# Three masked graph-attention layers on one core: the per-stage row tiles go through memory instead of TensorE and ScalarE

## The diff under test

In layers 2 and 3 the row tiles no longer come from TensorE and ScalarE. SyncE stores the fp32 columns `row_cols` to a scratch row in memory, 4 bytes a piece, and loads it back twice, each time spread over 128 partitions. It does so after it has issued the load of a mask chunk that waits for tile 55 of the stage. The four fills and four copies of these stages go, and so do the two fills and copies for the late version in the first stage; the tiles 56 to 63 of that stage are all ScalarE's now, where half were VectorE's. Row maxima run 13 tiles ahead where they ran 9, and the last stage of a layer takes 13 maxima of the stage after next in its last 9 tiles. In the last stage of layer 1, ScalarE makes 40 scores where it made 16. In layers 2 and 3, outside their last stages, ScalarE copies the parts and the turned sums a tile later, and some steps of finishing a stage's rows are moved by one or two tiles. The number of VectorE tiles in a middle stage stays 23; their places change.

```diff
@@ -25,7 +25,8 @@
 HALF = 4
 PROBS = 3
 AHEAD0 = 71
-AHEAD = 9
+AHEAD = 13
+EARLY_CHUNKS = 57
...
-MAX_TILES = (2, 5, 7, 10, 13, 15, 19, 21, 24, 26, 31, 34, 37, 40, 43, 46, 49, 52, 55, 58, 60, 61, 63)
+MAX_TILES = (2, 5, 7, 10, 13, 15, 19, 21, 24, 26, 31, 34, 36, 39, 42, 45, 47, 50, 53, 55, 58, 61, 63)
...
@@ -71,14 +72,12 @@
             return True
         if L == LAYERS - 1 and s == NS - 1:
             return u < 2
-        if L == 0 and s == NS - 1:
-            return u % 4 == 0
-        if L == 0 and u >= TS // 2:
+        if L == 0 and s < NS - 1 and u >= TS // 2:
             return u % 2 == 0
         if L > 0 and s == 0 and SB <= u < 5 * SB:
             return u % 4 != 2
         if L > 0 and s == 0 and u >= 5 * SB:
-            return u % 2 == 0
+            return u % 2 == 0 or u >= SPLIT
         if L > 0 and 0 < s < NS - 1:
             return u not in MAX_TILES
         return u % 8 not in (2, 5, 7)
...
-    TURN_AT = (1, 3)
+    def turn_at(L, s):
+        return (1, 3) if L == 0 or s == NS - 1 else (1, 4)
...
-    ELU_AT, SQUARE_AT = 9, 17
+    ELU_AT, SQUARE_AT = (9, 11, 11), (17, 17, 17)
+
+
+    def rows_by_dma(S):
+        return S >= NS
+
+    def rows_before(S):
+        return max(0, S - NS)
...
         if s == NS - 1:
             if L == LAYERS - 1:
                 return []
-            if u >= TS - AHEAD:
-                return [(S + 2, u - TS + AHEAD)]
+            if u > LAST_FIRST:
+                return [(S + 2, n) for n in range(AHEAD) if LAST_FIRST + 1 + n * (TS - LAST_FIRST - 1) // AHEAD == u]
             return [(S + 1, n) for n in range(SPLIT) if 6 + n * 7 // 8 == u]
...
-        first = [(S + 1, n) for n in range(AHEAD, 53)] + [(S, n) for n in range(SPLIT, TS)]
-        jobs = first + [(S + 1, n) for n in range(53, TS)]
+        first = [(S + 1, n) for n in range(AHEAD, EARLY_CHUNKS)] + [(S, n) for n in range(SPLIT, TS)]
+        jobs = first + [(S + 1, n) for n in range(EARLY_CHUNKS, TS)]
...
         mask_dram = nc.dram_tensor("mask_bytes", [CH, P, SB * W], I8, kind="Internal")
+        row_dram = nc.dram_tensor("row_scratch", [2, 2, W], F32, kind="Internal")
...
+
+            def rows_from_columns(S):
+                v, n = version(S, True), rows_before(S)
+                sp.wait_ge(prep_done, v + 1)
+                if n > 0:
+                    sp.wait_ge(s1_in, 16 * n)
+                    sp.wait_ge(r2_in, 16 * n)
+                sp.dma_start(row_dram[n % 2, :, :].rearrange("q (b p) -> p q b", p=P), row_cols[:, :, :],
+                             allow_slow_non_contiguous=True).then_inc(row_stored, 16)
+                sp.wait_ge(row_stored, 16 * (n + 1))
+                sp.wait_ge(relu_score, relus_to[TS * (S - 1) - 1])
+                sp.wait_ge(max_score, maxes_to[TS * (S - 1) + SPLIT - 1])
+                sp.dma_start(rows[:, S % 2, 0, :], row_dram[n % 2, 1:2, :].to_broadcast([P, W])).then_inc(s1_in, 16)
+                sp.dma_start(rows[:, v % 2, 1, :], row_dram[n % 2, 0:1, :].to_broadcast([P, W])).then_inc(r2_in, 16)
 
             for g in range(CH, 4 * CH):
                 held_by = before_of[g]
@@ -414,6 +436,8 @@
                     sp.wait_ge(stored[slot_of[at]], 16 * fills_of[at])
                 sp.dma_start(chunk(g).rearrange("p b w -> p (b w)"), mask_dram[at, :, :])\
                   .then_inc(chunk_in[slot_of[g]], 16)
+                if (g - SLOTS) % SB == SB - 2 and NS <= (g - SLOTS) // SB + 1 < NS * LAYERS:
+                    rows_from_columns((g - SLOTS) // SB + 1)
...
-                if jb < 4:
+                if jb < 4 and rows_by_dma(S):
+                    act.wait_ge(s1_in, 16 * (rows_before(S) + 1))
+                elif jb < 4:
                     act.wait_ge(fill_copied, fill_no[("s1", S, 1)] + 1)
                 act.activation(z(k), rows[:, S % 2, 0, :], ACT.Relu, bias=tb_col[:, lp, jb:jb + 1]).then_inc(relu_score, 1)
...
+                        lag = 1 if L == 0 or s == NS - 1 else 2
...
-                            if u == ELU_AT:
+                            if u - lag in turn_at(L, s) and not two_part(S - 1):
+                                copy_turned("turn", S - 1, turn_at(L, s).index(u - lag))
+                            if u == ELU_AT[L]:
                                 elu(S - 1)
-                            if u == SQUARE_AT:
+                            if u == SQUARE_AT[L]:
                                 square(S - 1)
...
                         if S < NS * LAYERS - 1:
-                            s1_at, r2_at = (S1_AT0, R2_AT0) if S < NS - 1 else (S1_AT, R2_AT)
-                            if u - 1 == PARTS_AT:
+                            if u - lag == PARTS_AT:
                                 copy_parts(version(S + 1, True))
-                            if u - 1 in s1_at:
-                                copy_s1(S + 1, s1_at.index(u - 1))
-                            if u - 1 in r2_at:
-                                copy_r2(version(S + 1, True), r2_at.index(u - 1))
+                            if not rows_by_dma(S + 1) and u - 1 in S1_AT0:
+                                copy_s1(S + 1, S1_AT0.index(u - 1))
+                            if not rows_by_dma(S + 1) and u - 1 in R2_AT0:
+                                copy_r2(version(S + 1, True), R2_AT0.index(u - 1))
...
                 dve.wait_ge(max_done, max_no[(S, n)])
+                stored_rows = rows_before(S) + (two_part(S) and not early)
+                if rows_by_dma(S) and stored_rows > 0:
+                    dve.wait_ge(row_stored, 16 * stored_rows)
...
-                if jb < 6 or split_of(S) <= jb < split_of(S) + 6:
+                if jb < 6 and rows_by_dma(S):
+                    dve.wait_ge(r2_in, 16 * (rows_before(S) + 1))
+                    dve.wait_ge(s1_in, 16 * (rows_before(S) + 1))
+                elif jb < 6:
                     dve.wait_ge(fill_copied, fill_no[("r2", v, 1)] + 1)
...
                 if L == 0:
                     return (6, 8, 10, 12, 14, 16, 18, 22, 24, 26, 28, 30)
-                return (6, 7, 9, 12, 14, 15, 20, 23, 25, 26, 28, 30)
+                return (8, 9, 11, 13, 15, 16, 20, 23, 25, 26, 28, 30)
...
                 into = z(k)
+                if jb == 0 or two_part(S) and jb == split_of(S):
+                    pe.wait_ge(fill_copied, fill_no[("parts", version_of(k))] + 1)
                 if by_relu(k):
-                    if k == SPLIT0:
-                        pe.wait_ge(fill_copied, fill_no[("parts", version(0))] + 1)
                     pe.wait_ge(relu_score, relus_to[k])
...
-                            if L > 0 and u in LATE_R2_AT:
-                                r2_fill(version(S), LATE_R2_AT.index(u))
...
-                            s1_at, r2_at = (S1_AT0, R2_AT0) if S < NS - 1 else (S1_AT, R2_AT)
                             if u == PARTS_AT:
                                 parts_fill(version(S + 1, True))
-                            if u in s1_at:
-                                s1_fill(S + 1, s1_at.index(u))
-                            if u in r2_at:
-                                r2_fill(version(S + 1, True), r2_at.index(u))
+                            if not rows_by_dma(S + 1) and u in S1_AT0:
+                                s1_fill(S + 1, S1_AT0.index(u))
+                            if not rows_by_dma(S + 1) and u in R2_AT0:
+                                r2_fill(version(S + 1, True), R2_AT0.index(u))
```

More of the change, by code:

```diff
@@ L115, in build @@
     S1_AT0, R2_AT0 = (58, 59), (60, 61)
-    S1_AT, R2_AT = (59, 60), (61, 62)
-    LATE_R2_AT = (49, 51)
     HSUM_AT = 40
@@ L120, in build @@
     COLUMNS_AT = 31
+    LAST_FIRST = 54
     LAST_TROW_AT = {33: 0, 35: 1, 36: 2}
-    ELU_AT, SQUARE_AT = 9, 17
+    ELU_AT, SQUARE_AT = (9, 11, 11), (17, 17, 17)
[3 more added lines that the diff above has]
+        return max(0, S - NS)
     def trow_at(u):
@@ L140, in build @@
             for u in range(TS):
-                if S > 0 and u in TURN_AT:
-                    count_fill(("turn", S - 1, TURN_AT.index(u)))
+                if S > 0 and u in turn_at(L, s):
+                    count_fill(("turn", S - 1, turn_at(L, s).index(u)))
                 if s == NS - 1 and L < LAYERS - 1 and trow_at(u):
@@ L151, in build @@
                         count_fill(("parts", version(S)))
-                    if L > 0 and u in LATE_R2_AT:
-                        count_fill(("r2", version(S), LATE_R2_AT.index(u)))
                 if S < NS * LAYERS - 1:
-                    s1_at, r2_at = (S1_AT0, R2_AT0) if S < NS - 1 else (S1_AT, R2_AT)
                     if u == PARTS_AT:
                         count_fill(("parts", version(S + 1, True)))
-                    if u in s1_at:
-                        count_fill(("s1", S + 1, s1_at.index(u)))
-                    if u in r2_at:
-                        count_fill(("r2", version(S + 1, True), r2_at.index(u)))
+                    if not rows_by_dma(S + 1) and u in S1_AT0:
+                        count_fill(("s1", S + 1, S1_AT0.index(u)))
```

(34 more changed lines are left out.)

## The program it belongs to

```python
# layers 1 to 3 (slopes 0.2, 0.2, 0.01); layer 1 takes its keys and values from another table
e = leaky_relu(s[:, None] + t[None, :], slope)      # s, t: one number per node
e = where(adj > 0, e, very_negative)
h_prime = softmax(e, axis=1) @ h
x = layernorm(x + elu(h_prime))
# layer 4
x = layernorm(x + relu((adj.T @ x) @ U.T / adj.sum(0)[:, None]))
```

## Baseline

| what | value |
|---|---|
| median of 3 runs | 3494.2 us (3491.78 to 3497.28) |
| profiled execution: its own time | 3494.83 us |
| its span, first to last instruction | 3493.0 us |
| TensorE busy | 3272.3 us (94%) |
| VectorE busy | 3118.4 us (89%) |
| ScalarE busy | 2969.7 us (85%) |
| row maximum on VectorE (line 796) | 1226 ns and an 82 ns read behind it, 1536 of them |
| VectorE score (line 876) | 1297 ns, 624 of them |
| ScalarE score (line 622) | 1118 ns, 912 of them |
| exponential (lines 633) | 1112 and 1109 ns, 1536 in all |

### Its profile

How to read it: one execution, slowest core, us unless ns; L and a number is a source line. 1 busy time by engine, 2 the same in 40 slices (tenths; PEclk the granted TensorE clock), 3 DMA queues, 4 the chain that set the end, 5 groups by cost and what they waited for, 6 DMA issues and landing times.

```text
span 3493.0 us, 86458 instructions
## 1 busy us (share of the span) xinstructions
PE 3272.3 (94%) x36772; PEld 1453.8 (42%) x36772; DVE 3118.4 (89%) x4924; ACT 2969.7 (85%) x2990; POOL 410.1 (12%) x414
## 2 busy tenths in 40 slices
PE   3899999999999898999999999899999999998998
PEld 2333333333333333444444443334444444444776
DVE  6989898898987999999999997999999999978887
ACT  1898778787887668999999999898999999987876
POOL 2001010010110431000000002510000000000233
PEclk8899999999999999999999999999999999999999
DMA  9998787787873111112112221111222222223763
GB/s 146 134 206 127 116 122 119 111 121 115 123 116 98 50 62 62 69 68 77 71 72 74 74 74 71 63 63 62 74 74 74 74 74 74 74 74 110 262 256 97
DMA packets 118083, 347.46 MB, mean 99 GB/s; under 512 B 15296, under 2 KB 84928, under 8 KB 84928
## 3 DMA queue, kind: packets, MB, share of 16 engines
q0 software_dynamic: 67584, 67.12, 21.0%
q1 hardware_dynamic: 45984, 270.62, 20.9%
q10 hardware_dynamic: 4128, 4.19, 0.6%
HBM read 474.02 MB, written 69.21 MB: 156 GB/s over the span
## 4 chain that ended last, share of the span: by engine, by line
PE 41%; issue 21%; ACT 19%; DVE 16%; POOL 2%; SPq 0%; DMA 0%; DVEq 0%; ACTq 0%; POOLq 0%
PE banks L1234 15%; ACT prob L633 14%; PE banks L1221 9%; DVE scrap L796 7%; PE banks L1242 5%; PE banks L1329 5%; ACT banks L622 4%; DVE banks L876 4%; PE banks L1209 3%; POOL e_small L529 1%; ACT rows L545 1%; PE banks L1155 1%; PE banks L1196 1%; DVE adj_f L1033 0%; PE banks L1117 0%
## 5 line engine op out<-in xcount | busy, mean ns | idle before, releaser
L796 DVE CUSTOM_DVE_ANT_0 scrap<-t_row,ring 128x1024 int8<-128x1024 f32 x1536 | 1824.0, 1226 | 12.1 <-ACT t_row L637 3.9
L1234 PE MATMUL banks<-prob,h_mem 128*64 128x512 f32 x6144 | 1625.8, 609 | 48.3 <-ACT prob L633 26.3
L633 ACT ACTIVATE prob<-banks,at_col 128x1024 f32<-128x1024 f32 x912 | 1014.2, 1112 | 156.5 <-PE banks L1221 151.2
L1221 PEld LDWEIGHTS banks<-big_diag,ring 128*64 128x64 fp8e4 x24576 | 762.8, 110 | 714.6 <-issue 446.3
L1221 PE MATMUL banks<-big_diag,ring 128*64 128x128 bf16 x24576 | 974.6, 222 | 73.3 <-DVE banks L876 72.7
L876 DVE SCALAR_TENSOR_TENSOR banks<-rows,nb_col 128x1024 f32<-128x1024 f32 x624 | 806.7, 1297 | 263.6 <-ACT prob L633 207.1
L622 ACT ACTIVATE banks<-rows,tb_col 128x1024 f32<-128x1024 f32 x912 | 1019.5, 1118 | 9.7
L633 ACT ACTIVATE prob<-banks,t_col 128x1024 f32<-128x1024 f32 x624 | 692.1, 1109 | 87.4 <-PE banks L1221 87.0
L1209 PEld LDWEIGHTS banks<-rows_sb,sel 3*128 3x128 bf16 x1824 | 85.5, 91 | 748.0 <-ACT banks L622 518.8
L1234 PEld LDWEIGHTS banks<-prob,h_mem 128*64 128x64 f32 x6144 | 308.0, 136 | 186.0 <-ACT prob L633 128.3
L1209 PE MATMUL banks<-rows_sb,sel 3*128 3x512 bf16 x1824 | 355.1, 386 | 5.3 <-ACT banks L622 4.2
(11 more groups left out here) (176 smaller groups left out, 986.2 us busy)
## 6 DMA issues: line engine op xcount, KB each, us to landing
ring<-mask_bytes SPq DMA_DIRECT2D x192, 1024.0 KB, 4.8
ring<-in_adj POOLq DMA_DIRECT2D x128, 512.0 KB, 12.4
mask_bytes<-ring SPq DMA_DIRECT2D x64, 1024.0 KB, 4.6
out_x<-x_cur SPq DMA_DIRECT2D x8, 256.0 KB, 3.7
prob<-in_L_gnn_a SPq DMA_DIRECT2D x6, 0.2 KB, 6.7
prob<-in_L_gnn_W SPq DMA_DIRECT2D x3, 16.0 KB, 6.6
h_mem<-in_L_gnn_entity_embs ACTq DMA_DIRECT2D x1, 0.2 KB, 13.4
x_cur<-in_x ACTq DMA_DIRECT2D x1, 0.2 KB, 24.8
```

The source lines that it names most:

```text
L633: act.activation(prob[:, k % PROBS, :], z(k), ACT.Exp, bias=shift[:, lp, jb:jb + 1]).then_inc(exp_done, 1)
L796: dve.tensor_tensor_reduce(scrap[:, no % 2, :], t_row[:, W * c:W * c + W], chunk(g)[:, b, :], 1.0, -3.0e38, ALU.subtract, ALU.max, part_ma ...
L1221: last = pe.matmul(into[F * i:F * i + F, P * b:P * b + P], edges8(g)[:, b, at:at + F], big_diag[:, :], start=False, stop=False, skip_group ...
L1234: last = pe.matmul(banks[F * h:F * h + F, 6, :], x_aug[:, jb, :], prob[:, k % PROBS, BANK * h:BANK * h + BANK], start=fresh, stop=False, s ...
```

## On the chip

The edit cost 1.0% of the run time.

The kernel became slower: 3529.11 us (median of 4 runs, 3524.72 to 3536.46) against 3495.53 us for the kernel before. The ratio is 1.010, with a 95% interval of 1.0080 to 1.0119.

The account below looks back on a forecast made before the run. ScalarE was taken to set the pace in layers 2 and 3's middle stages, VectorE close behind. Terms of -30, -8, -6, +3 and +3 us sum to -38 us: 3456 us, range 3425 to 3496.

Parts of the forecast that it names:

- the new path fits into its slack: Row path from about tile 53 to tile 62: 16.3 us of loads and store in 16.6 us, almost no slack.
- 3 us for late rows: At some turns between stages the rows come late; 3 us added to the forecast time in all.
- The rival that the prediction named: Store in 2048 4-byte pieces takes longer; rows 6 us late at 15 turns, 90 us, about 3543 us; chance of slower 0.17.
- The copies off ScalarE's chain: Middle stages of layers 2 and 3: 3.5 us of copies and waits go, 2.5 us counted for each of 12, -30 us.
- VectorE becomes an equal limit: Middle stages of layers 2 and 3: VectorE keeps its 111 us a stage, so 2.5 of 3.5 us are counted.
- The last stage of layer 1: VectorE, full there, loses 24 scores (31 us); TensorE gains 24 mask additions and soon limits: -6 us.
- The first stages of layers 2 and 3: Four VectorE scores (1297 ns) go to ScalarE: -8 us for both stages.
- The last stage of layer 2: VectorE, full there, gets four more maxima (5.2 us) while ScalarE sheds copies: +3 us.

## Review

### Why the prediction was wrong

The prediction was 3456 us, a gain of 38 us; the kernel lost 34. The main cause of the loss is that the row tiles reach ScalarE too late at the turns from one stage to the next (4.6 us on average at the 12 that end a middle stage), because storing 2048 separate 4-byte numbers takes about 13 us. With those numbers stored in 32-byte pieces, all else as in the change (the rows then come back in a wrong order, so this measures only the time), the kernel took 3449.17 us where the changed kernel took 3529.11; with the 4-byte store kept but issued ahead of the chunk load that stood in front of it, 3460.38 us. Both have practically no wait for the rows left, where the changed kernel has 57.6 us.

**The step that failed: the new path fits into its slack.** The prediction gave the path 16.6 us, nine tiles, and counted 4.8 us for the chunk load, 6.7 us for the store and 4.8 us for the row loads, 16.3 us together, with 3 us for late rows in all. In one turn of the changed kernel the slack was 14.3 us, from the issue of the chunk load at 1516.84 us to 1531.11 us, when ScalarE was ready for the rows. The path took 18.9 us: 0.4 us of issue, 13.1 us of store behind the chunk load, 5.4 us until the rows were there. So the path was 2.6 us longer than counted and the slack 2.3 us shorter.

The mis-sized term of the path is the store. Its 6.7 us came from a load of 0.2 KB, a transfer of 64 pieces and not 2048; issued ahead of the chunk load the store took 11.0 us. The chunk load in front was oversized instead: 4.8 us were counted, and the store was about 2 us longer behind it (13.1 against 11.0), so that only 13.1 stood against 11.5. The slack was 7.8 tiles and not nine. Ahead of it 5.6 us lay unused, because SyncE's queue gets to the store only when the chunk load, which waits for tile 55, has been issued, while VectorE's preparation of the columns was over at 1511.23 us.

**What a late row tile costs.** Without late rows a middle stage took 113.80 us, with them 120.31: 6.5 us, of which ScalarE's wait is 4.6 us on average. The rest fits TensorE's clock, though no run tried that by itself. After 1.08 us of products at 1531.15 us TensorE stood idle, and its next group began at 1537.03; the mean granted clock was 0.51 from 1534 to 1538 us and 0.63 from 1538 to 1542, then 1.00 again. In stretches of 1 us it was 0.50 from 1535 to 1540, which is the lower of its two levels, 1.2 and 2.4 GHz:

```profile
1530.00:1534.00 4.00, 2.23 (x24) 0.77 (x20) 2.29 (x4) 1.10 (x1) 0.00 (x0) 1.00 0.68 113
1534.00:1538.00 4.00, 0.97 (x12) 0.57 (x14) 0.05 (x1) 2.23 (x3) 0.00 (x0) 0.51 0.98 387
1538.00:1542.00 4.00, 4.00 (x52) 1.86 (x50) 4.00 (x6) 3.02 (x4) 0.00 (x0) 0.63 0.07 29
1542.00:1546.00 4.00, 4.00 (x34) 1.49 (x30) 1.95 (x4) 4.00 (x5) 0.00 (x0) 1.00 0.00 0
```

At each of the 12 turns behind a middle stage's late rows the clock fell to 0.50 in the same way, for 3 to 7 us. As an estimate, the 3.5 us from 1537 us until the clock rose, worked at half clock, cost about 1.8 us. The timeline shows the slower work in the instructions (start us, us, engine, line): four products with the values took 1.08 us before the wait and 1.92 us after it.

```profile
1531.15 1.08 PE L1264 MATMUL banks<-prob,h_mem 128*64 128x512 f32 x4
1537.03 0.61 PE L1239 MATMUL banks<-rows_sb,sel 3*128 3x512 bf16 x2 [4.79 <-ACT banks L648]
...
1538.42 1.92 PE L1264 MATMUL banks<-prob,h_mem 128*64 128x512 f32 x4
```

The Trainium skill, "TensorE: Matmul & The Clock Gate", Part 1, says that the array's clock is gated to one of these two levels by how busy TensorE has been. The trace agrees: the clock fell in a stall and came back under work.

**The rival that the prediction named was the truth.** It said that rows 6 us late at each of 15 turns would cost 90 us and bring 3543 us, and its chance for slower was 0.17. Late rows cost 80 us (3529.11 against 3449.17), 5.3 us a turn. ScalarE's wait alone is 3.8 us on average over 15 turns (57.6 / 15), at most 5.7.

**The copies off ScalarE's chain: right, and nearly the size counted.** The prediction counted 2.5 us for a middle stage, 30 us in 12. With the rows in time a middle stage went from 117.48 to 113.80 us, a gain of 3.7 us each and 44 us in all. About 1.0 us of it comes from the new order of tiles, which the sum had at nothing: with the fills and copies put back and this order kept a middle stage took 116.49 us. So the copies and their waits gave 2.7 us. The reason for counting 2.5 of 3.5 us, that VectorE becomes an equal limit, is not borne out: with the rows in time it was busy for 572.39 of 600 us and ScalarE for 586.25.

**The last stage of layer 1: right, and undersized.** Moving 24 scores from VectorE to ScalarE was to give 6 us. That part alone took the kernel before from 3492.44 to 3484.18 us, 8.3 us, and the stage from 166.47 to 157.78. In the changed kernel the stage took 157.17 us.

**The first stages of layers 2 and 3: wrong in sign.** Four VectorE scores less were to give 8 us in both together; they took 9.8 us more (272.22 to 282.05). Making the last eight tiles ScalarE's alone left them at 273.04 us, so the scores taken from VectorE gave nothing. The row maxima 13 tiles ahead alone brought them to 277.29 us, half of the loss. In the changed kernel, in the third layer's first stage VectorE has one idle time of 4.37 us ahead of a row maximum, where it had 1.62 before; that it waits there for the last part of the key row is argued from the program and was not tried. The other half, near 5 us, stays open: of what is left, the moved copies and finishing steps were not run alone, nor the maxima and the late tiles together.

**The last stage of layer 2** was to lose 3 us and gained 0.8.

**The sum without late rows came out by luck.** Without its 3 us for late rows the prediction was a gain of 41 us; the kernel with 32-byte pieces gained 43 (3492.44 to 3449.17). The terms behind it were off in both directions: 44 us in place of 30 in the middle stages and 9 in place of 6 in the last stage of layer 1, against a loss of 10 in the first stages where 8 were to be gained.

### What to carry to other kernels

A path through memory that replaces work on a busy engine is worth its gain only if it ends before the first reader is ready, so its length and its slack have to be sized separately and at the place where the queue really issues it: here 18.9 us stood against 14.3. Count the pieces of a transfer, not its bytes: 8 KB in 4-byte pieces took 11.0 us by itself, and the same 8 KB in 32-byte pieces 4.6 us behind a 1 MB load. As this program lays the columns out, the larger pieces bring the rows back in a wrong order; a kernel that puts that right was not run, and the fastest one here that keeps the order, with the store ahead of the chunk load, took 3460.38 us. When a change loses at a stage's turn and gains within it, measure the stages one by one: 3.7 us gained and 6.5 us lost in a stage were one net number in the whole time.

### What the runs showed of the hardware

The long store hardly keeps the DMA engines busy. In the kernel with the store issued first, their share is 0.35 for the first 2.6 us and then 0.02 for 8 us, until the row load that waits for the store is issued at 1525.88 us:

```profile
1514.90:1517.50 2.60, 2.53 (x40) 1.38 (x40) 2.60 (x4) 2.58 (x3) 0.00 (x0) 1.00 0.35 3
1517.50:1525.50 8.00, 7.81 (x100) 3.35 (x98) 8.00 (x13) 6.81 (x8) 0.00 (x0) 1.00 0.02 2
1525.50:1532.00 6.50, 5.91 (x86) 2.75 (x80) 5.60 (x9) 6.50 (x8) 0.00 (x0) 1.00 0.79 267
```

The 3 GB/s of the first stretch are about the 8 KB of the store. So most of the store's 11 us lies between the last recorded transfer and the completion that its semaphore tells. Its page counts 33,536 more packets under 512 B than before (48,832 against 15,296), 2096 for each of the 16 stores, near the 2048 numbers of one.

The Trainium skill, "DMA: Bandwidth & Descriptors", "Anatomy of one DMA", says of a DMA that GpSimd issues that most of its fixed cost of about 2 us is the receipt of the last write, longest where memory is the target. This store was issued by SyncE; the trace is alike in kind, but with 2048 small pieces the wait behind the transfers was about 8 us. Why so many small writes are confirmed so late, no run here shows.
